# A convolution-attention and expert kernel: VectorE's operations interleaved within a mixing step, another order of all engines behind the last convolution, the last tile's gated rows in halves

## The chip, the cores and the metric

One core of a Trainium2 chip runs the kernel. The metric is the device time of one execution in microseconds, median of three. TensorE multiplies matrices, VectorE (DVE), ScalarE (ACT) and GpSimd (POOL) work elementwise, SyncE (SP) issues DMAs. Each engine runs its own list of instructions in order, and they are tied by semaphores.

## The reference

`x` is 16 x 128 x 256 float32. Two residual layers:

```
n   = layernorm(x)                                   # rows of 256, float32
kv  = n.reshape(B,16,8,1,256) * ctx.reshape(B,16,1,8,256)    # per head: all 8 x 8 pairs
y   = causal convolution of kv with k[head] along the last axis + kv * bias
x   = x + sum over i of y[:, :, i, j, :] * ctx[:, :, i, :]
n   = layernorm(x)
probs   = softmax(30 * tanh(n @ w_gate / 30))        # 8 experts, the best 2 kept
x   = x + sum over e of (silu(n @ w1[e]) * (n @ w3[e])) @ w2[e] * weight[e]
```

The tokens are 2048 rows of 256; each expert is 256 to 512 to 256.

## The kernel before

**Mixing, steps 0 to 15, one head each.** A step `t` handles head `t` for all 16 batches. The rows are transposed (`transpose_vc`, L1081), GpSimd multiplies all pairs (`products`, L474, two tiles `kv` of 128 x 1024, in two buffers by head), TensorE convolves by Toeplitz blocks (`conv(t, 0)` with 4 instructions of 512 columns, `conv(t, 1)` with 8), VectorE multiplies by ctx into `z` (`scale_by_c`) and sums over i into `mixT` (`sum_i`), TensorE transposes back into one half of `mix_ps` (`mix_rows`). The other half of `mix_ps` holds the bias term (`skip_rows`); VectorE multiplies it by ctx and adds x into `base` (`make_base`), adds `mix_ps` and `base` into the new row `xn` (`add_base`), and takes its moments (`moments`, `moments_end`).

VectorE's order in step `t` (L972): `scale_by_c(t,0)`, `sum_i(t,0)`, `add_base(t-1)`, `moments(t-1)`, `make_base(t)`, `moments_end(t-1)`, in steps 10, 11, 12 two or three operations of the first table of tiles, in even steps from 4 `choose` for a pair of heads (top 2 of 8 and the one-hot `hot`), in odd steps from 5 `place` (places in the experts' regions, `dest`), then `scale_by_c(t,1)`, `sum_i(t,1)`.

TensorE's order in step `t` (L1194): `conv(t,0)`, `transpose_vc(t+2)`, `skip_rows(t)`, `mix_rows(t-1)`, in even steps `logits`, in odd steps `rank`, `conv(t,1)`, in odd steps `transpose_rows` of a pair for the logits. In step 15 `rank` and the transposes of the first two tiles' rows stand ahead of `mix_rows(14)`.

GpSimd's in step `t` (L514): `products(t+1,0)`, in odd steps `powers` (the power -0.5 for both layernorms), `products(t+1,1)`, `skip_in(t+1)`, from step 6 `send(t-6)`: two indirect DMAs that scatter a head's rows, with weight and row number, into the regions of their experts in HBM. `send` waits for `dest` (VectorE, `place`), the weights (ScalarE, `weigh`) and the second copy of the rows (ScalarE, `copy_rows`). ScalarE takes the moments of the first layernorm (`stats`, from step to step for head `t+4`), normalises, copies out of PSUM, makes the rows. SyncE loads x and ctx, the weights of all experts, and stores `xn`.

**Experts.** 39 tiles of 128 rows. The first four (`EARLY`) hold rows of full regions known early, and are computed with plain float32 weights W13; every later tile uses weights and rows split into a high and a low part (three products each): ScalarE makes the high parts of an expert's weights in two halves (`high_chunks(e)`), VectorE the low ones (`low_chunks(e)`). A tile goes: `load_tile` (SyncE), `transpose_x` (TensorE), `take_xT` (ScalarE, high part or plain), `low_x` (VectorE, `xTl`), h1 and h3 (TensorE: `early_h1`, `early_h3`, or `late_h1`, `late_h3`), `gate` of ScalarE (silu) and `gate` of VectorE (`gated`), `transpose_g`, `take_gT` (VectorE), `times_w2` (TensorE), `weigh_y` (ScalarE, `ys`), `add` (GpSimd: an indirect DMA that adds the rows to the output). `meta` (VectorE) takes weights and row numbers out of the loaded block `xin` and waits for the addition four tiles back. Each addition waits until the one before has landed, and `weigh_y` until the one two tiles back has.

SyncE loads tile 4 only when all scatters and the fill blocks (`fill_behind`, by SyncE and ScalarE) have landed. From tile 6 on all engines run a loop over tiles with lags 0, 1 and 2. TensorE's body for `s`:

```
if now_h:
    late_h1(s - 1, 1 - q)
if now_x:
    transpose_x(s, q)
if now_y:
    transpose_g(s - 2, q)
if now_h:
    late_h3(s - 1, 1 - q)
if now_y:
    times_w2(s - 2, q)
```

The order between the last convolution and tile 6 is written out by hand on each engine.

## Time and profile before

| | |
|---|---|
| median of 3 runs | 351.21 us (350.45 to 351.31) |
| the profiled execution | 352.85 us |
| its span | 351.1 us |
| granted TensorE clock, mean | 0.989 |
| TensorE busy | 329.7 us (94%) |
| VectorE busy | 216.3 us (62%) |
| ScalarE busy | 143.0 us (41%) |
| GpSimd busy | 176.8 us (50%) |

A granted clock of 1 is TensorE's 2.4 GHz, 0.5 is 1.2 GHz. The busy time of TensorE contains matmuls in flight, whose ends are modelled, so it is above its work. Shares of the whole span mix the stages; the argument is made by stage. A row of a timeline gives the start, the length, engine, line, operation and operands; a bracket tells how long the engine had been idle before it, and what ended that.

### The profile page before, as it was taken

The page shows a single profiled execution, that of the slowest core. Times are in us where ns is not written, and L with a number is a line of the kernel's source. Part 1 is how long each engine was busy: PE and PEld are TensorE (multiplying, and loading weights), DVE is VectorE, ACT ScalarE, POOL GpSimd, SP SyncE. Part 2 cuts the span into 40 slices and gives each one's busy share as a digit, 9 for nine tenths or more (in the row PEclk, how much of TensorE's full clock was granted, in tenths as well). Part 3 has the DMA queues.
Part 4 walks back from the last instruction along what each step waited for, and adds up shares of the span by engine and source line. Part 5 has one row for each costly group of instructions (what it writes and reads, how often), then busy time and mean ns, then how long its engine had stood idle before and what let it go on. Part 6 is the DMA issues. An engine that isn't in the chain of part 4 may idle for free.

```text
span 351.1 us, 6415 instructions
## 1 busy us (share of the span) xinstructions
PE 329.7 (94%) x1495; PEld 236.1 (67%) x1496; DVE 216.3 (62%) x521; ACT 143.0 (41%) x384; POOL 176.8 (50%) x153
## 2 busy tenths in 40 slices
PE   7999999999889999887999999999999999999980
PEld 7454555545445555565888888888888888888860
DVE  5889999999998995775787234334324323432420
ACT  3466666747634227366552322322322232232220
POOL 5878588979998917643223323313322332332331
PEclk9999999999989999999999999999999999999997
DMA  5667878999967313742332333233133223213000
GB/s 174 155 132 215 258 227 208 278 283 312 327 238 240 92 46 122 220 73 45 55 62 35 59 60 47 40 60 58 27 60 59 36 44 60 48 33 60 4 0 0
DMA packets 37896, 39.99 MB, mean 114 GB/s; under 512 B 5360, under 2 KB 32752, under 8 KB 37872
## 3 DMA queue, kind: packets, MB, share of 16 engines
q1 hardware_dynamic: 29712, 30.36, 30.3%
q0 software_dynamic: 7152, 8.43, 14.5%
q10 hardware_dynamic: 1008, 0.92, 0.9%
q8 instruction: 10, 0.16, 0.2%
q14 instruction: 14, 0.11, 0.1%
HBM read 26.14 MB, written 16.56 MB: 122 GB/s over the span
## 4 chain that ended last, share of the span: by engine, by line
PE 67%; DVE 17%; issue 9%; ACT 2%; DMA 2%; POOLq 1%; DVEq 0%; POOL 0%; ACTq 0%
PE conv_ps L1238 27%; PE conv_ps L1108 9%; PE rank_ps L1285 8%; PE gate_ps L1285 8%; DVE z L804 8%; PE mix_ps L1274 4%; PE vc_ps L1156 2%; DVE mixT L810 2%; PE conv_ps L1216 2%; DVE mix_ps L832 1%; DVE xn L820 1%; ACT W13h L317 1%; PE conv_ps L1285 1%; PE gate_ps L1134 1%; DMA xr<-in_x_dram 1%
## 5 line engine op out<-in xcount | busy, mean ns | idle before, releaser
L533 POOL DMA_INDIRECT out_dram<-ys,idx x39 | 61.6, 1579 | 135.6 <-ACT ys L725 126.0
L1108 PE MATMUL conv_ps<-kv,toep 128*128 128x512 f32 x192 | 89.1, 607 | 0.1
L1025 DVE COPY gT<-mix_ps 128x512 f32<-128x512 f32 x35 | 24.2, 691 | 92.4 <-PE mix_ps L1274 92.4
L1238 PE MATMUL conv_ps<-W13h,xTh 128*128 (+1 forms) x140 | 63.9, 457 | 1.6 <-DVE xTl L1010 1.6
L480 POOL TENSOR_TENSOR kv<-vcT 128x1024 f32<-128x1024 f32 x30 | 58.5, 1962 | 9.0 <-PE conv_ps L1108 7.6
L1108 PEld LDWEIGHTS conv_ps<-kv,toep 128*128 128x128 f32 x192 | 35.3, 193 | 35.9 <-issue 35.5
L1238 PE MATMUL conv_ps<-W13h,xTl 128*128 (+1 forms) x140 | 55.2, 394 | 0.0
L1238 PE MATMUL conv_ps<-W13l,xTh 128*128 (+1 forms) x140 | 55.0, 393 | 0.0
L804 DVE TENSOR_TENSOR z<-conv_ps,vcT 128x1024 f32<-128x1024 f32 x32 | 38.9, 1217 | 2.5 <-PE conv_ps L1108 2.3
L810 DVE TENSOR_REDUCE mixT<-z 128x128 f32<-128x1024 f32 x32 | 39.0, 1220 | 1.1
L497 POOL DMA_INDIRECT regions<-rows,dest x32 | 31.7, 990 | 8.4 <-issue 7.4
L1285 PE MATMUL gate_ps<-W,gT 128*128 (+1 forms) x144 | 34.1, 380 | 0.9 <-DVE gT L1025 0.9
L1019 DVE TENSOR_TENSOR gated<-act,conv_ps 128x512 f32<-128x512 f32 x38 | 26.0, 686 | 10.7 <-issue 6.8
L1285 PE MATMUL rank_ps<-W,gT 128*128 (+1 forms) x136 | 32.1, 379 | 0.0
L1238 PEld LDWEIGHTS conv_ps<-W13h,xTh 128*128 128x128 f32 x140 | 26.4, 189 | 6.9 <-issue 2.0
L1285 PEld LDWEIGHTS gate_ps<-W,gT 128*128 128x128 f32 x144 | 27.1, 189 | 5.3 <-issue 1.1
L1238 PEld LDWEIGHTS conv_ps<-W13h,xTl 128*128 128x128 f32 x140 | 26.3, 188 | 6.1
L1238 PEld LDWEIGHTS conv_ps<-W13l,xTh 128*128 128x128 f32 x140 | 26.5, 189 | 3.8
L1285 PEld LDWEIGHTS rank_ps<-W,gT 128*128 128x128 f32 x136 | 25.8, 190 | 4.0
L725 ACT ACTIVATE ys<-gate_ps,wt 128x256 f32<-128x256 f32 x18 | 8.5, 474 | 48.5 <-PE gate_ps L1285 48.5
L705 ACT ACTIVATE xTh<-vc_ps 128x256 fp32r<-128x256 f32 x35 | 13.4, 382 | 33.3 <-PE vc_ps L1156 33.2
L725 ACT ACTIVATE ys<-rank_ps,wt 128x256 f32<-128x256 f32 x17 | 8.1, 474 | 44.5 <-PE rank_ps L1285 44.5
(176 smaller groups left out, 458.7 us busy)
## 6 DMA issues: line engine op xcount, KB each, us to landing
W<-in_L_ffn_w_dram SPq DMA_DIRECT2D x24, 512.0 KB, 6.1
xin<-regions SPq DMA_DIRECT2D x39, 129.0 KB, 2.5
kpad<-in_L_xattn_k_dram SPq DMA_DIRECT2D x16, 128.0 KB, 3.8
toep<-kpad SPq DMA_DIRECT2D x16, 128.0 KB, 3.7
out_dram<-xn SPq DMA_DIRECT2D x16, 128.0 KB, 4.4
xr<-in_x_dram SPq DMA_DIRECT2D x14, 128.0 KB, 4.4
cr<-in_ctx_dram SPq DMA_DIRECT2D x14, 128.0 KB, 4.3
regions<-filler SPq DMA_DIRECT2D x12, 129.0 KB, 3.4
```

The source lines that it names most:

```text
L480: pool.tensor_tensor(kv[:, h % 2, m], v.unsqueeze(2).to_broadcast([P, B, NH, NH]), c.unsqueeze(3).to_broadcast([P, B, NH, NH]), ALU.mult). ...
L497: pool.indirect_dma_start(out=regions, out_offset=bass.IndirectOffsetOnAxis(ap=dest[:, h % SLOTS, c:c + 1], axis=0), in_=rows[:, h % SLOTS ...
L533: pool.indirect_dma_start(out=out_rows, out_offset=bass.IndirectOffsetOnAxis(ap=idx[q4][:, :], axis=0), in_=ys[q][:, :], in_offset=None, b ...
L725: act.activation(ys[q][:, :], y[:, 0:L], ACT.Copy, scale=wt[:, q4, :]).then_inc(s_ys, 1)
L804: dve.tensor_tensor(z[:, m], conv_ps[m][:, :].rearrange("p (b j i) -> p b j i", b=B, j=NH), cb.unsqueeze(2).to_broadcast([P, B, NH, NH]), ...
L810: dve.tensor_reduce(mixT[:, h % 2, m, :], z[:, m].rearrange("p b j i -> p (b j) i"), AX.X, ALU.add).then_inc(s_mixT, 1)
L1019: dve.tensor_tensor(gated[:, r, :], act1[:, r, :], h3, ALU.mult).then_inc(s_gated, 1)
L1025: dve.tensor_copy(gT[:, q].rearrange("p m t -> p (m t)"), g).then_inc(s_gT, 1)
L1108: mm = pe.matmul(conv_ps[m][:, c * 512:(c + 1) * 512], toep[:, h % 3, (m - n) * P:(m - n + 1) * P], kv[:, h % 2, n].rearrange("p b j i -> ...
L1238: mm = pe.matmul(bank, x_part[:, r, m, :], w_part, start=(m == 0 and w_part is high and x_part is xTh), stop=(m == LB - 1 and x_part is xTl))
L1274: mm = pe.transpose(g[:, m * P:(m + 1) * P], gated[:, q, m * P:(m + 1) * P], ident[:, :])
L1285: mm = pe.matmul(y[:, 0:L], gT[:, q, m, :], W2[:, bass.ds(e, 1), m, :], start=(m == 0), stop=(m == KB - 1))
```

## The change

No arithmetic changes. In a mixing step VectorE's `add_base(t-1)` comes between `scale_by_c(t,0)` and `sum_i(t,0)`, the skip product is split from `make_base` and comes ahead of the moments, the end of `choose` (`mark`) and the end of `place` (`place_end`) come between `scale_by_c(t,1)` and `sum_i(t,1)`. In step 15 `place(5)` takes the room of the moments of head 14, which run behind the loop. Behind the last convolution the hand-written order of GpSimd, ScalarE, VectorE and TensorE changes. At the end, TensorE does the second-last tile's products with W2 before the last tile's h3, and the last tile is gated, transposed and copied in two halves.

```
@@ -535,8 +535,10 @@
...

+            for h in range(H - 6, H - 4):
+                send(h)
             powers(PAIRS - 1)
-            for h in range(H - 6, H):
+            for h in range(H - 4, H):
                 send(h)
@@ -729,8 +731,8 @@
...
             var2(PAIRS - 1)
+            weigh(PAIRS - 2)
             make_rows(PAIRS - 1)
-            weigh(PAIRS - 2)
             copy_rows(PAIRS - 1)
@@ -738,8 +740,8 @@
...
             gate(1, 1)
+            take_xT(3, 1)
             gate(2, 0)
-            take_xT(3, 1)
             fill_behind(act, SP_FILLS, E)
@@ -747,13 +749,13 @@
...
             high_chunks(act, 0)
+            high_chunks(act, 1)
             weigh_y(1, 1)
-            high_chunks(act, 1)
+            high_chunks(act, 2)
             weigh_y(2, 2)
-            high_chunks(act, 2)
             take_xT(4, 0)
+            high_chunks(act, 3)
             weigh_y(3, 3)
-            high_chunks(act, 3)
             take_xT(5, 1)
@@ -824,12 +826,14 @@
...

-            def make_base(h):
-
-                landed(dve, s_x, h)
+            def skip_times_c(h):
                 dve.wait_ge(s_skps, h + 1)
...
                 dve.tensor_tensor(mix_ps[:, SKIP], mix_ps[:, SKIP], cr[:, h % RING, :], ALU.mult).then_inc(s_skip, 1)
+
+            def make_base(h):
+
+                landed(dve, s_x, h)
                 dve.wait_ge(s_skip, h + 1)
@@ -850,6 +854,9 @@
...
                     dve.max_index(best_at[:, a, :], best[:, a, :], ex[:, a, :]).then_inc(s_best_at, 1)
+
+            def mark(p):
+
                 dve.wait_ge(s_best_at, 2 * p + 2)
@@ -859,7 +866,6 @@
...

-                s = 2 * p % SLOTS
                 dve.wait_ge(s_rankps, p + 1)
@@ -870,6 +876,9 @@
...
                 dve.tensor_reduce(destf[:, :, :], hpos[:, :, :, :], AX.X, ALU.add).then_inc(s_destf, 1)
+
+            def place_end(p):
+                s = 2 * p % SLOTS
                 dve.tensor_copy(after_pair(p), ranks(p)[:, 2, :]).then_inc(s_next, 1)
@@ -971,12 +980,18 @@
...
                 scale_by_c(t, 0)
-                sum_i(t, 0)
                 if t >= 1:
                     add_base(t - 1)
+                sum_i(t, 0)
+                skip_times_c(t)
+                if t == H - 1:
+                    place(PAIRS - 3)
+                elif t >= 1:
                     moments(t - 1)
                 make_base(t)
-                if t >= 1:
+                if t == H - 1:
+                    place_end(PAIRS - 3)
+                elif t >= 1:
                     moments_end(t - 1)
@@ -987,14 +1002,20 @@
...
                     choose((t - 4) // 2)
-                if t % 2 == 1 and t < H - 1 and is_pair((t - 5) // 2):
+                routed = t % 2 == 1 and t < H - 1 and is_pair((t - 5) // 2)
+                if routed:
                     place((t - 5) // 2)
+                scale_by_c(t, 1)
+                if t % 2 == 0 and is_pair((t - 4) // 2):
+                    mark((t - 4) // 2)
+                if routed:
+                    place_end((t - 5) // 2)
                     if t == 2 * EARLY_PAIR + 5:
...
                                           ALU.subtract).then_inc(s_setup, 1)
-                        dve.wait_ge(s_setup, 12)
-                scale_by_c(t, 1)
                 sum_i(t, 1)
+                if t == 2 * EARLY_PAIR + 5:
+                    dve.wait_ge(s_setup, 12)

@@ -1024,20 +1045,25 @@
...

-            place(PAIRS - 3)
+            moments(H - 2)
+            moments_end(H - 2)
             add_base(H - 1)
...
             choose(PAIRS - 2)
+            mark(PAIRS - 2)
             place(PAIRS - 2)
+            place_end(PAIRS - 2)
             done = [0]
...
             choose(PAIRS - 1)
+            mark(PAIRS - 1)
             place(PAIRS - 1)
+            place_end(PAIRS - 1)
             dve.wait_ge(s_next, PAIRS)
@@ -1053,17 +1079,41 @@
...
             take_gT(3, 1)
+            low_x(4, 0)
             low_chunks(dve, 1)
             meta(4, 0)
-            low_x(4, 0)
+            low_x(5, 1)
+            gate(4, 0)
             meta(5, 1)
-            low_x(5, 1)
             low_chunks(dve, 2)
-            gate(4, 0)
+
+            def halves(t):
+                return [t[:, a * (INNER // 2):(a + 1) * (INNER // 2)] for a in range(2)]
+
+            def gate_last(n, r):
+                dve.wait_ge(s_act, n + 1)
+                dve.wait_ge(s_h3, n + 1)
+                dve.wait_ge(s_gTps, n - 1)
+                for g, a, h3 in zip(halves(gated[:, r, :]), halves(act1[:, r, :]), halves(h3_bank[r])):
+                    dve.tensor_tensor(g, a, h3, ALU.mult).then_inc(s_gated, 1)
+
+            def take_gT_last(n, q):
+                dve.wait_ge(s_y, n - 1)
+                for a, bank in ((0, gT_bank), (1, xT_bank)):
+                    dve.wait_ge(s_gTps, n + 1 + a)
+                    dve.tensor_copy(gT[:, q, a * (KB // 2):(a + 1) * (KB // 2), :].rearrange("p m t -> p (m t)"),
+                                    bank[:, 0:INNER // 2]).then_inc(s_gT, 1)

...
                 now_meta, now_h, now_y = live
+                if isinstance(s, int) and s == TILES:
+                    take_gT(s - 2, q)
+                    gate_last(s - 1, 1 - q)
+                    return
+                if isinstance(s, int) and s == TILES + 1:
+                    take_gT_last(s - 2, q)
+                    return
                 if now_y:
@@ -1291,9 +1341,9 @@
...
             early_h1(0, 1)
+            early_h3(0, 0)
             mix_rows(H - 1)
             logits(PAIRS - 2)
-            early_h3(0, 0)
             early_h3(0, 1)
@@ -1308,11 +1358,11 @@
...
             early_h1(2, 1)
+            transpose_x(3, 1)
             pe.wait_ge(s_xn, H)
...
             transpose_g(0, 0)
-            transpose_x(3, 1)
             pe.wait_ge(s_dest, PAIRS)
@@ -1332,9 +1382,37 @@
...

+            def last_tile(n, q):
+
+                e = expert_of(n)
+                KH = KB // 2
+                for a, bank in ((0, gT_bank), (1, xT_bank)):
+                    pe.wait_ge(s_gated, n + 1 + a)
+                    pe.wait_ge(s_gT, n)
+                    for m in range(KH):
+                        mm = pe.transpose(bank[:, m * P:(m + 1) * P],
+                                          gated[:, q, (a * KH + m) * P:(a * KH + m + 1) * P], ident[:, :])
+                    mm.then_inc(s_gTps, 1)
+                pe.wait_ge(s_ys, n - 1)
+                for m in range(KB):
+                    if m % KH == 0:
+                        pe.wait_ge(s_gT, n + 1 + m // KH)
+                    mm = pe.matmul(y_bank[q][:, 0:L], gT[:, q, m, :], W2[:, bass.ds(e, 1), m, :],
+                                   start=(m == 0), stop=(m == KB - 1))
+                mm.then_inc(s_y, 1)
+
             def tile(s, q4, live):
...
                 now_x, now_h, now_y = live
+                if isinstance(s, int) and s == TILES:
+                    transpose_g(s - 2, q)
+                    late_h1(s - 1, 1 - q)
+                    times_w2(s - 2, q)
+                    late_h3(s - 1, 1 - q)
+                    return
+                if isinstance(s, int) and s == TILES + 1:
+                    last_tile(s - 2, q)
+                    return
                 if now_h:
...
```

## Rows read from the trace of the kernel before

**Rows 1.** Windows: stretch, length, busy us of PE, PEld, DVE, ACT, POOL; clock, DMA, GB/s.

```profile
0.00:127.10 127.10, 120.86 (x465) 66.59 (x467) 117.08 (x257) 70.00 (x232) 102.79 (x101) 0.99 0.76 219
127.10:168.00 40.90, 35.97 (x163) 23.45 (x162) 28.51 (x93) 22.54 (x46) 19.63 (x17) 1.00 0.43 106
168.00:338.20 170.20, 170.20 (x858) 144.25 (x857) 70.04 (x172) 49.54 (x104) 51.23 (x33) 1.00 0.28 46
```

**Rows 2.** Timeline of VectorE: start, length, line, operation, count, idle time before it and its end.

```profile
72.64 1.22 DVE L804 TENSOR_TENSOR z<-conv_ps,vcT 128x1024 f32<-128x1024 f32 x1
73.89 1.22 DVE L810 TENSOR_REDUCE mixT<-z 128x128 f32<-128x1024 f32 x1
75.03 1.22 DVE L804 TENSOR_TENSOR z<-conv_ps,vcT 128x1024 f32<-128x1024 f32 x1
...
77.41 0.41 DVE L820 TENSOR_TENSOR xn<-mix_ps,base 128x256 f32<-128x256 f32 x1
77.86 0.43 DVE L825 BATCH_NORM_STATS2 st<-xn 128x6 f32<-128x256 f32 x1
78.20 0.41 DVE L832 TENSOR_TENSOR mix_ps<-mix_ps,cr 128x256 f32<-128x256 f32 x1
78.65 0.42 DVE L834 TENSOR_TENSOR base<-mix_ps,xr 128x256 f32<-128x256 f32 x1
...
79.99 1.23 DVE L804 TENSOR_TENSOR z<-conv_ps,vcT 128x1024 f32<-128x1024 f32 x1
...
88.70 1.22 DVE L804 TENSOR_TENSOR z<-conv_ps,vcT 128x1024 f32<-128x1024 f32 x1
...
106.09 1.23 DVE L804 TENSOR_TENSOR z<-conv_ps,vcT 128x1024 f32<-128x1024 f32 x1 [0.98 <-PE conv_ps L1108]
```

**Rows 3.** Timeline of TensorE, steps 3 and 4 of the mixing.

```profile
32.16 3.60 PE L1108 MATMUL conv_ps<-kv,toep 128*128 128x512 f32 x8
...
38.84 0.96 PE L1134 MATMUL gate_ps<-wg,xT 128*128 128x8 f32 x8
39.65 5.40 PE L1108 MATMUL conv_ps<-kv,toep 128*128 128x512 f32 x12
```

**Rows 4.** Timeline of GpSimd, steps 11 and 12.

```profile
92.37 1.04 POOL L472 TENSOR_TENSOR rstd<-ve,neg_half 128x4 f32<-128x4 f32 x1 [0.35 <-ACT ve L561]
...
106.21 1.95 POOL L480 TENSOR_TENSOR kv<-vcT 128x1024 f32<-128x1024 f32 x1 [0.70 <-PE conv_ps L1108]
```

**Rows 5.** Timeline of ScalarE, the last row moments of an input.

```profile
90.50 0.42 ACT L553 ACTIVATE junk<-xr 128x256 f32<-128x256 f32 x1 [3.08 <-DMA xr<-in_x_dram]
```

**Rows 6.** Granted clock, one stretch of step 12.

```profile
101.60:105.00 3.40, 3.40 (x5) 1.31 (x4) 3.00 (x17) 0.30 (x2) 2.93 (x4) 0.54 0.24 71
```

**Rows 7.** Waits of TensorE, 127 to 168 us: total, times, longest.

```profile
PE conv_ps L1238 <- DVE xTl L1010: 1.6, 2, 1.4
PE vc_ps L1156 <- DMA xin<-regions: 0.9, 1, 0.9
PE mix_ps L1274 <- DVE gated L1019: 0.9, 1, 0.9
PE rank_ps L1216 <- ACT xTe L701: 0.7, 1, 0.7
```

**Rows 8.** Timeline of GpSimd behind the last convolution.

```profile
131.87 0.72 POOL L472 TENSOR_TENSOR rstd<-ve,neg_half 128x2 f32<-128x2 f32 x1 [7.70 <-ACT ve L594]
...
146.86 0.96 POOL L497 DMA_INDIRECT regions<-rows,dest  x1 [0.30 <-issue]
```

**Rows 9.** Timeline of TensorE, products with W2 of the last two tiles.

```profile
336.51 1.89 PE L1285 MATMUL rank_ps<-W,gT 128*128 x8
339.70 1.99 PE L1285 MATMUL gate_ps<-W,gT 128*128 x8 [0.87 <-DVE gT L1025]
```

**Rows 10.** Timeline of GpSimd, the last two additions.

```profile
339.79 1.55 POOL L533 DMA_INDIRECT out_dram<-ys,idx  x1 [3.38 <-ACT ys L725]
343.43 1.55 POOL L533 DMA_INDIRECT out_dram<-ys,idx  x1 [2.09 <-DMA out_dram<-ys,idx]
```

## The prediction

> **What bounds the kernel now.** I read the windows first [rows 1]. From 168.00 to 338.20 us TensorE is busy all the time: the experts' tiles there are its own products, and the change leaves their number and length alone. In 127.10 to 168.00 it is busy 35.97 of 40.90 us, so at most 4.9 us can be had by reordering. In the mixing VectorE is busiest by busy time less gaps (117.08 of 127.10 us), with GpSimd at 102.79 and TensorE at 120.86, whose matmul records include time in flight. Then the timelines. In step 9 VectorE's operations follow each other without a gap, and the next `z` starts after 7.35 us (72.64 to 79.99) [rows 2]. Step 10, with the table's operations, takes 8.71 (79.99 to 88.70). So VectorE's stream sets the end of these steps, but not alone: TensorE needs 7.49 us from one second convolution to the next where the step has logits and row transposes (32.16 to 39.65, no wait in between) [rows 3]; and GpSimd, from the start of one power to the end of its next first product, needs 13.84 - 0.70 + 1.95 = 15.1 us for two steps, 7.5 a step, once it also scatters rows [rows 4]. Around 65 to 97 us ScalarE twice waits some 3 us for an x block; the last of these ends at 90.50 [rows 5]. Last, the waits of TensorE behind the mixing [rows 7] and the ending [rows 9, 10].
>
> **Interleaving in the step.** An operation that waits for the one just before it starts later than one that does not: `z` to `mixT` is 73.89 - 72.64 = 1.25 us, `mixT` to `z`, of the same length, 75.03 - 73.89 = 1.14; `xn` to `st` is 0.45, `st` to the skip product 0.34, the skip product to `base` again 0.45 [rows 2]. So a broken dependence gives 0.11. Every step from 1 on breaks three (z to sum, xn to moments, skip product to base): 0.33. A step with routing breaks the second z to sum too, and the one in front of `mark` or of the destination copy: 0.2 more, 0.55 together. Nothing is added but order. The waits that `add_base` now meets behind `z` are for `mix_rows` of the step before, which is queued behind the two convolutions' transposes and the skip product; in step 9 `z` takes 1.22, and the four transposes, the skip product and the mix transposes behind the same convolution about 1.3 by my estimate from the 7.49 us, so it costs up to 0.1 when TensorE is late and nothing when VectorE is.
>
> What of this reaches the end? A loop stands beside it: second convolution (3.60), z (1.25), sum (1.22), two transposes and their semaphores (some 0.3), logits in even steps (39.65 - 38.84 = 0.81) or the ranks (some 0.15), next second convolution [rows 2, 3]. It gives 7.2 us for an even step and 6.5 for an odd one, in steps without routing 6.4. The plain steps took 7.35 odd (7.2 without the counts' extra) and about 7.4 even. Hence: steps 1 to 4: nothing. Odd steps 5, 7, 9, 13: to 6.6, 0.6 each, 2.4. Even plain steps 6, 8, 14: 0 to 0.1, I take 0. Steps 10 to 12, where VectorE has the table's work and TensorE waits for it: the whole 0.55, 1.6. Step 15: nothing (its first place and end-of-place take the room of the moments, which run behind the loop). Sum 4.0. Against it: GpSimd's 7.5 a step is longer than 6.9, and what it has in hand is the slack of two `kv` buffers; the x block that lands at 90.50 leads over ScalarE, GpSimd's power and ScalarE's rows to TensorE's row transposes before the first convolution of step 12, and with DMA engines full it comes perhaps 0.7 earlier, not 3. VectorE has 2.4 us of work of the step before as cover there, so I charge 0.6. Mixing: 3.4 us gained. Bounds: below 0 (everything held by supply), above 5.0 (4.0 and the clock: in 101.60 to 105.00 the granted clock was 0.54, near the 1.2 GHz level, after TensorE had idled for `mixT`, and `z` then waited 0.98 [rows 2, 6]; that may or may not recur).
>
> The Trainium skill, page "VectorE: DVE Perf Modes", section "The DRAIN you can't avoid", says that VectorE cannot gain by dropping semaphores between chained operations, since the next waits for the pipe anyway. By it the interleaving would be worth nothing. The rows differ: 1.25 against 1.14 [rows 2]. It is the first rival.
>
> **Order behind the last convolution.** TensorE's waits there are 1.6 for `xTl`, 0.9 for the block `xin`, 0.9 for `gated`, 0.7 for `xTe` [rows 7], and some 0.8 in small ones.
> - `send` of heads 10 and 11 ahead of the last power. GpSimd idles 7.70 us before that power, and the last scatter starts at 146.86 [rows 8]. The four DMAs need the destinations of pair 5, which step 15 now computes before its second z, and rows long written. A DMA costs 1.28 (from the power's end at 132.6 to the twelfth start at 146.86, eleven intervals and a little): four fit in 5.1 us before 131.87, so the power is not late. Eight are left; the last two heads need pair 7's destinations (about 140), so the last starts near 144: 2.8 earlier. SyncE waits for all scatters and fills before it loads tile 4; the fills, untouched, land at about 150, so the block comes about 2.3 earlier and the 0.9 goes.
> - `transpose_x(3)` before the h3 of tile 2 and `take_xT(3)` before `gate(2)`: the 0.7 goes; `gate(2)` is delayed by 0.4, beside TensorE's h3.
> - `early_h3(0,0)` before `mix_rows(15)`: 0.86 of work in a wait of 0.4; the logits come 0.3 later, TensorE's total falls by 0.4.
> - `weigh(6)` before `make_rows(7)`: 0.6 of ScalarE in its wait for the power; nothing.
> - High halves one earlier, each `weigh_y` behind one more (2.0 us): tile 1's result is delayed some 0.5, and the additions wait for each other's landing anyway. `take_xT(4)` no longer stands behind a fresh pair of high chunks. `low_x(4)` before low chunks 1, `low_x(5)` and `gate(4)` before `meta(5)` and low chunks 2 (2.35 us): the `gated` wait goes and the `xTl` wait falls to about 1.0, since `take_xT(5)` still stands behind `weigh_y(3)`, which needs the second addition landed. Then low chunks 2 stand in front of `take_gT(4)`: 0.4 new.
> - Rows of pair 7 depend on the power: where TensorE now comes 0.8 earlier to `transpose_rows(7)`, it waits 0.5.
>
> Sum: 0.9 + 0.7 + 0.4 + 0.9 + 0.6 + 0.6 (small waits moved under work) - 0.9 = 3.2. Bounds: 1.0 (fills or the landed addition hold everything) and 4.9.
>
> **Last tile.** The second-last tile's products with W2 move ahead of the last tile's h3 (six matmuls, 1.4 us), so its addition starts 1.4 earlier. Before, the last addition waited for that landing: 3.64 behind it [rows 10]. Now its own path counts. From the end of the W2 products (336.51 + 1.89 = 338.40) to the addition's start: 339.79 - 338.40 = 1.39. The last tile's W2 products end at 341.69 [rows 9]. Its h3 ends 1.7 later than before, and halves let gate, transposes and copy overlap, about 1.7 less; so 341.69 again, and the addition starts at 343.08 in place of 343.43 [rows 10]. Gain 0.35, bounds -0.5 and 1.4.
>
> **Sum.** 3.4 + 3.2 + 0.4 = 7.0. The profiled execution took 352.85 us (span 351.1): 345.85. It stands 1.64 above the median of 351.21, so 344.2 for the median.
>
> **Rivals.**
> - The chained order costs nothing and interleaving gives nothing (the page's rule). For: the page. Against: the two kinds of pairs above. Then 351.21 - 3.6 = 347.6. Chance 0.06.
> - Supply holds the mixing: GpSimd's 15.1 for two steps, or the x blocks. For: 3.08 us of wait [rows 5], DMA engines full. Against: GpSimd still waits 0.70 for a convolution [rows 4]. Mixing gives 1: 346.6. Chance 0.16.
> - The tail of the mixing gains little, as fills and additions landed set tile 4 and 5: second part 1.0, 346.4. Chance 0.08.
> - Slower: `add_base`, now in front of the sum, waits in each step for `mix_rows`. Before, 1.13 us of sum covered it. If transposes of xhat come late, every step pays the wait w, and the sum and the second z stand behind it in the queue. Against 0.25 gained a step on average, the mixing loses from w = 0.25 on; the whole loses from w = 0.5 in 15 steps; at w = 0.8 it is 15 x 0.8 - 7 = 5 slower: 356. For: TensorE's order. Against: 0.1 by my estimate. Chance 0.05.
> - My forecast: 0.65.
>
> 0.3% (1.05 us) is about what a measurement can tell. The first three rivals and the forecast lie faster, together 0.95, but for the part of the second and third where both go wrong together (0.07), which lies within 0.3%. Faster 0.88, same 0.07, slower 0.05. The likeliest case's own range is 342.0 to 346.0. To hold 8 in 10: down to 341.5 (mixing 5.0 and the rest 4.7), up to 348.0 (supply holding and the transition at half).
>
> **What would show it.** `z` to the next operation 1.13 instead of 1.25; odd steps near 6.6, even near 7.2, step 10 near 8.1; `add_base` without idle time before it. The last scatter some 3 us earlier against the last `z`; no wait for `xTe`, `xin` or `gated`; one wait for `xTl` of about 1. The last two additions about 4.7 us apart (343.08 against 339.79 - 1.4 = 338.39), the second waiting for its own `ys`. Wrong if VectorE idles for `mix_ps`, if GpSimd no longer waits for TensorE and the convolutions wait for `kv`, or if TensorE's clock falls more often.

## The result and the profile after

The changed kernel takes 345.78 us, median of five runs (345.33 to 347.69), against 350.83 for the kernel before (350.45 to 351.31, five runs). The ratio is 0.9864, with a 95% interval of 0.9837 to 0.9891 (written in brackets from here on): 5.05 us faster, where 7.0 were forecast and 344.2 for the median. The profiled execution took 347.69 (span 345.9) against 352.85 (351.1): 5.16 less, and this is the difference that the traces can divide.

Windows of the changed kernel, cut where the last `z` and tile 6 now begin; columns as in [rows 1].

```profile
0.00:125.50 125.50, 119.78 (x465) 66.32 (x467) 113.39 (x260) 69.98 (x232) 102.73 (x101) 0.99 0.76 223
125.50:163.00 37.50, 35.50 (x165) 23.68 (x164) 27.94 (x89) 22.78 (x46) 18.61 (x17) 1.00 0.44 110
163.00:333.00 170.00, 170.00 (x857) 143.71 (x855) 69.35 (x171) 50.01 (x105) 51.23 (x33) 1.00 0.28 46
```

| part | before | after | gain | forecast |
|---|---|---|---|---|
| to the last `z`, of step 15 | 127.10 | 125.50 | 1.60 | 3.4 |
| from there to tile 6's first product | 40.94 | 37.21 | 3.73 | 3.2 |
| from there to the last addition's start | 175.39 | 175.56 | -0.17 | 0.35 |
| sum | | | 5.16 | 7.0 |

VectorE, steps 8 and 9 of the changed kernel (start, length, line, operation, idle time before). It answers to [rows 2].

```profile
72.04 1.23 DVE L806 TENSOR_TENSOR z<-conv_ps,vcT 128x1024 f32<-128x1024 f32 x1 [0.69 <-PE conv_ps L1158]
...
73.30 1.22 DVE L812 TENSOR_REDUCE mixT<-z 128x128 f32<-128x1024 f32 x1
74.44 1.22 DVE L806 TENSOR_TENSOR z<-conv_ps,vcT 128x1024 f32<-128x1024 f32 x1
75.57 0.41 DVE L822 TENSOR_TENSOR xn<-mix_ps,base 128x256 f32<-128x256 f32 x1
75.90 1.21 DVE L812 TENSOR_REDUCE mixT<-z 128x128 f32<-128x1024 f32 x1
77.03 0.42 DVE L832 TENSOR_TENSOR mix_ps<-mix_ps,cr 128x256 f32<-128x256 f32 x1
77.36 0.42 DVE L827 BATCH_NORM_STATS2 st<-xn 128x6 f32<-128x256 f32 x1
77.69 0.41 DVE L838 TENSOR_TENSOR base<-mix_ps,xr 128x256 f32<-128x256 f32 x1
...
78.73 1.23 DVE L806 TENSOR_TENSOR z<-conv_ps,vcT 128x1024 f32<-128x1024 f32 x1
```

From start to start, `z` to `xn` is 1.13, the sum to the skip product 1.13, the skip product to `st` 0.33, `st` to `base` 0.33. Each broken pair is 0.11 to 0.12 shorter, as forecast, and `xn` has no idle time before it. Step 9 takes 6.69 us (72.04 to 78.73), before 7.35. The even step ahead of it, step 8, shows the other limit: its second `z` (72.04) waits 0.69 for a convolution of TensorE. TensorE in steps 7 to 9, the counterpart of [rows 3]:

```profile
60.75 3.68 PE L1158 MATMUL conv_ps<-kv,toep 128*128 128x512 f32 x8
64.27 0.60 PE L1176 MATMUL gate_ps<-ident,rows 128*128 128x128 f32 x4
64.71 1.88 PE L1158 MATMUL conv_ps<-kv,toep 128*128 128x512 f32 x4
...
68.33 5.40 PE L1158 MATMUL conv_ps<-kv,toep 128*128 128x512 f32 x12
```

From 60.75 to 68.33, with no gap, are 7.58 us of TensorE's own work. Before, no second `z` of steps 5 to 11 shows a wait for a convolution: there VectorE was the last to be ready.

Steps between the second `z` of one head and of the next, us (step t ends with `z` of head t):

| | 1 to 4 | 5 | 6 | 7 | 8 | 9 | 10 | 11 | 12 | 13 | 14 | 15 |
|---|---|---|---|---|---|---|---|---|---|---|---|---|
| before | 27.75 | 7.19 | 7.38 | 7.17 | 7.53 | 7.35 | 8.71 | 8.37 | 9.02 | 7.19 | 7.38 | 6.44 |
| after | 27.75 | 6.68 | 7.58 | 6.68 | 7.57 | 6.69 | 9.05 | 8.19 | 9.05 | 6.68 | 7.35 | 6.45 |

The odd plain steps gave 2.17. The steps with the table's operations, 10 to 12, gave nothing: 26.29 for 26.10. VectorE in steps 10 and 11 of the changed kernel (step 11 starts at 87.78):

```profile
85.01 1.28 DVE L897 TENSOR_SCALAR full_s<-cnt_a 1x8 int32<-1x8 int32 x1
86.33 0.62 DVE L898 TENSOR_TENSOR_SCAN upto<-one_row,full_s 1x8 f32<-1x8 f32 x1
...
93.81 1.15 DVE L904 TENSOR_TENSOR past<-tile_f,upto 1x32 f32<-1x32 f32 x1
```

GpSimd, the same stretch (count 2 is two operations in a row):

```profile
82.38 3.86 POOL L480 TENSOR_TENSOR kv<-vcT 128x1024 f32<-128x1024 f32 x2
86.19 0.72 POOL L490 TENSOR_TENSOR u<-xhat,cr 128x256 f32<-128x256 f32 x1
...
94.21 0.72 POOL L490 TENSOR_TENSOR u<-xhat,cr 128x256 f32<-128x256 f32 x1
```

And VectorE before, step 10:

```profile
86.45 0.55 DVE L888 TENSOR_SCALAR full_s<-cnt_a 1x8 int32<-1x8 int32 x1
87.03 0.62 DVE L889 TENSOR_TENSOR_SCAN upto<-one_row,full_s 1x8 f32<-1x8 f32 x1
```

Operations on eight elements take 1.28 and 0.62, and each ends 0.04 to 0.05 after an elementwise operation of GpSimd: `full_s` at 86.29 (GpSimd's products end at 86.24), `upto` at 86.95 (`u` ends at 86.91). VectorE now comes to `full_s` 1.44 earlier, its end comes only 0.71 earlier (before, 87.00), as the end of GpSimd's products does. The same holds for `past` in step 11: it ends at 94.96, 0.03 after `u` (94.93). Together, `full_s`, `upto`, `past` and the operation behind it, `past_n`, take 3.23 us in the changed kernel and took 2.06 before, 1.17 less, about what the new order was to give in steps 10 and 11 (twice 0.55).

Step 12 is another case. There the table's two operations take 0.12 and 0.17, and the second `z` waits for TensorE, whose granted clock is at its lower level, 1.2 GHz (0.57 over 100 to 104 us, 0.50 over 100 to 102). VectorE and TensorE in the changed kernel, and TensorE in a second profile of the same kernel at full clock (`e9_after_again`, below):

```profile
105.02 1.23 DVE L806 TENSOR_TENSOR z<-conv_ps,vcT 128x1024 f32<-128x1024 f32 x1 [1.66 <-PE conv_ps L1158]
```

```profile
99.60 7.09 PE L1158 MATMUL conv_ps<-kv,toep 128*128 128x512 f32 x12
```

```profile
100.11 5.40 PE L1158 MATMUL conv_ps<-kv,toep 128*128 128x512 f32 x12
```

Before, that wait was 0.98 [rows 2]. It grew by 0.68, more than the 0.55 that VectorE came earlier.

Behind the mixing, the waits of TensorE (total, times, longest), where [rows 7] had 1.6, 0.9, 0.9 and 0.7:

```profile
PE gate_ps L1176 <- ACT rows L610: 1.0, 1, 1.0
PE vc_ps L1206 <- DMA xin<-regions: 0.4, 1, 0.4
PE gate_ps L1335 <- DVE gT L1046: 0.4, 1, 0.4
PE conv_ps L1266 <- ACT ys L727: 0.2, 1, 0.2
```

GpSimd there, first and last of the twelve scatters and the power between them; it answers to [rows 8]. The power has no idle time before it: the four early scatters now hold it.

```profile
126.31 0.95 POOL L497 DMA_INDIRECT regions<-rows,dest  x1 [3.20 <-DVE dest L886]
...
131.08 0.72 POOL L472 TENSOR_TENSOR rstd<-ve,neg_half 128x2 f32<-128x2 f32 x1
...
143.46 0.96 POOL L497 DMA_INDIRECT regions<-rows,dest  x1 [0.30 <-issue]
```

The ending, TensorE first (with [rows 9]) and then GpSimd's last two additions (with [rows 10]):

```profile
329.82 1.89 PE L1335 MATMUL rank_ps<-W,gT 128*128 x8
...
333.67 0.44 PE L1393 MATMUL mix_ps<-ident,gated 128*128 128x128 f32 x2 [0.57 <-DVE gated L1098]
...
334.88 1.99 PE L1400 MATMUL gate_ps<-W,gT 128*128 x8 [0.45 <-DVE gT L1104]
```

```profile
333.21 1.55 POOL L533 DMA_INDIRECT out_dram<-ys,idx  x1 [2.11 <-DMA out_dram<-ys,idx]
338.27 1.55 POOL L533 DMA_INDIRECT out_dram<-ys,idx  x1 [3.51 <-ACT ys L727]
```

### The profile page after: what moved, and what is told of

Its sections match the earlier page's. It is cut to its first block, busy times and chain, and to the rows that moved or that the text cites. A ratio compares the mean times of both kernels' runs of the same rounds, so it can differ in the third digit from the quotient of the medians.

```text
span 345.9 us, 6433 instructions
## 1 busy us (share of the span) xinstructions
PE 328.1 (95%) x1495; PEld 235.6 (68%) x1496; DVE 212.3 (61%) x523; ACT 143.2 (41%) x384; POOL 175.7 (51%) x153
## 4 chain that ended last, share of the span: by engine, by line
PE 79%; DVE 6%; DMA 5%; issue 3%; SPq 2%; ACT 2%; POOL 1%; POOLq 1%; DVEq 0%; ACTq 0%
PE conv_ps L1288 27%; PE conv_ps L1158 19%; PE gate_ps L1335 9%; PE rank_ps L1335 8%; PE mix_ps L1324 4%; DMA xr<-in_x_dram 3%; PE vc_ps L1206 2%; PE mix_ps L1147 2%; PE conv_ps L1266 1%; PE vc_ps L1137 1%; PE mix_ps L1168 1%; PE gate_ps L1184 1%; DVE mixT L812 1%; DMA regions<-filler 1%; PE gate_ps L1176 1%
## 5 line engine op out<-in xcount | busy, mean ns | idle before, releaser
L533 POOL DMA_INDIRECT out_dram<-ys,idx x39 | 60.6, 1555 | 134.8 <-ACT ys L727 100.3
L1046 DVE COPY gT<-mix_ps 128x512 f32<-128x512 f32 x34 | 23.5, 691 | 88.6 <-PE mix_ps L1324 88.6
L1335 PE MATMUL gate_ps<-W,gT 128*128 (+1 forms) x136 | 32.2, 380 | 0.4 <-DVE gT L1046 0.4
L1040 DVE TENSOR_TENSOR gated<-act,conv_ps 128x512 f32<-128x512 f32 x37 | 25.3, 686 | 9.5 <-issue 7.4
L1335 PEld LDWEIGHTS gate_ps<-W,gT 128*128 128x128 f32 x136 | 25.6, 189 | 4.8 <-DVE gT L1046 0.8
```

The source lines that it names most:

```text
L533: pool.indirect_dma_start(out=out_rows, out_offset=bass.IndirectOffsetOnAxis(ap=idx[q4][:, :], axis=0), in_=ys[q][:, :], in_offset=None, b ...
L1040: dve.tensor_tensor(gated[:, r, :], act1[:, r, :], h3, ALU.mult).then_inc(s_gated, 1)
L1046: dve.tensor_copy(gT[:, q].rearrange("p m t -> p (m t)"), g).then_inc(s_gT, 1)
L1335: mm = pe.matmul(y[:, 0:L], gT[:, q, m, :], W2[:, bass.ds(e, 1), m, :], start=(m == 0), stop=(m == KB - 1))
```

## The experiments

Four kernels ran on each of three chips; a ratio is against the kernel before on the same chip (medians there 353.22, 352.55 and 352.59). Diffs are cut to their core.

**One part at a time.** `e1_interleave_only` has only the new order within the steps and step 15:

```
 before: scale_by_c, sum_i, add_base, moments, make_base, ...
 e1:     scale_by_c, add_base, sum_i, skip_times_c, moments, make_base, ...
```

> The kernel before with only the interleaving within a mixing step (and its consequences in step 15). Theory A, from the trace after (last z starts 1.6 us earlier: 125.50 against 127.10): 1.3 to 1.9 us faster than before. Theory B, the step bought nothing by itself and the mixing's gain is drift: within 0.5 us of before. My prediction's own term was 3.4.

Measured: 350.90, 0.9935 [0.9911, 0.9960], 2.3 us. Odd steps 6.68, even 7.57, as in the change; step 10 takes 9.74. The interval is 1.4 to 3.1 us and holds the 1.3 to 1.9 expected from the trace only at its lower end; the forecast's own 3.4 lies outside it. In its profile step 12 has 7.34 instead of 9.05, for the clock did not fall there (below). That the new order gives nothing is refuted.

`e2_behind_only` has only the order behind the last convolution:

```
+            for h in range(H - 6, H - 4):
+                send(h)                     # ahead of the last powers
...
-            meta(5, 1)
-            low_chunks(dve, 2)
+            meta(5, 1)                      # behind low_x(5) and gate(4)
+            low_chunks(dve, 2)
```

> The kernel before with only the other order behind the last convolution (GpSimd, ScalarE, VectorE, TensorE), old steps, old ending. Theory A (TensorE's waits go; in the trace after 3.7 us between the last z and tile 6): 3.0 to 4.0 us faster, a little less than in the full change, since pair 5's destinations come only behind the loop here and the early scatters of heads 10 and 11 start some 4 us later. Theory B (the early scatters are the whole of it and need step 15's new place): under 2 us.

Measured: 355.65, 1.0064 [1.0039, 1.0090]: slower, which neither theory had. GpSimd in its trace:

```profile
130.62 0.95 POOL L497 DMA_INDIRECT regions<-rows,dest  x1 [6.57 <-DVE dest L879]
...
135.40 0.72 POOL L472 TENSOR_TENSOR rstd<-ve,neg_half 128x2 f32<-128x2 f32 x1
...
147.25 0.96 POOL L497 DMA_INDIRECT regions<-rows,dest  x1 [6.10 <-DVE dest L879]
```

Without step 15's new place for pair 5, its destinations come late, and the four scatters hold the power behind them (135.40 against 131.87 [rows 8]); TensorE then waits 4.2 for rows, and right behind that wait its granted clock falls:

```profile
138.00:146.00 8.00, 8.00 (x28) 4.48 (x27) 1.39 (x11) 4.39 (x11) 2.54 (x3) 0.57 0.17 62
```

By an estimate from this row, 8.00 us at 0.57 hold 3.4 us more than the same work at 1.00 would, which stands beside the 4.2 of waiting. All six executions of e2 have a mean granted clock of 0.980 or 0.981; those of the kernel before on that chip have 0.983 to 0.994. The forecast had costed the four scatters in front of the power at nothing because step 15 computes the destinations early. Without that they cost more than they give.

`e3_tail_only` has only the last tile's form; `e4_old_tail` is the whole change without it. The same lines are added to before in e3 and taken from the change in e4, on VectorE and TensorE:

```
                 if isinstance(s, int) and s == TILES:
                     take_gT(s - 2, q)
                     gate_last(s - 1, 1 - q)
...
                 if isinstance(s, int) and s == TILES:
                     transpose_g(s - 2, q)
                     late_h1(s - 1, 1 - q)
                     times_w2(s - 2, q)
                     late_h3(s - 1, 1 - q)
                     return
                 if isinstance(s, int) and s == TILES + 1:
                     last_tile(s - 2, q)
```

> The kernel before with only the new ending: the second-last tile's products with W2 before the last tile's h3, last tile in halves. Theory A, from the trace after, where the last addition starts 0.17 us later against the last h1 of tile 6 than before: 0.1 to 0.3 us slower. Theory B (my prediction's term): 0.35 us faster. Both are near what five rounds can tell; the profile's last rows decide.

> The changed kernel with the old ending. Theory A: 0.1 to 0.3 us faster than the change (345.78), so 345.5 or so; theory B: 0.35 slower than the change. If the parts add up, this run's gain over before is the sum of the first two runs' gains, about 5.2 us.

Measured: e3 352.86, 1.0004 [0.9982, 1.0026]; e4 347.73, 0.9837 [0.9807, 0.9867]. The new ending is worth nothing that can be told. In e4's trace the last two additions start at 334.68 and 338.33, in the changed kernel at 333.21 and 338.27: the first one's 1.47 does not reach the second.

**The early scatters.** `e5_late_sends` is the change with the scatters of heads 10 and 11 behind the power again, `e6_behind_late_sends` is e2 with the same edit.

```
-            for h in range(H - 6, H - 4):
-                send(h)
             powers(PAIRS - 1)
-            for h in range(H - 4, H):
+            for h in range(H - 6, H):
                 send(h)
```

> The changed kernel, but with the scatters of heads 10 and 11 behind the last power again, as before. Theory A (they fill GpSimd's idle time and bring the block of tile 4 earlier): the last scatter starts about 146.5 in place of 143.5, TensorE waits some 2.5 us for the block of tile 4 in place of 0.4, and the gain over before shrinks from 1.4% to about 0.8% (2 us lost). Theory B (the fills and the weights set tile 4 anyway): within 0.5 us of the change.

> The kernel before with the new order behind the last convolution except for the early scatters: old steps, old ending. Theory A (in the run with the early scatters and old steps the power stood 4.7 us behind four scatters that waited for pair 5's destinations, and TensorE waited 4.2 us for the rows): without them the loss goes and 1.0 to 2.5 us are gained over before. Theory B (another of the moves is what slows): still slower than before.

Measured: e5 347.93, 0.9872 [0.9832, 0.9913]; e6 348.88, 0.9907 [0.9877, 0.9937]. In e5's trace TensorE waits 2.6 for the block `xin` (0.4 in the change), as theory A has it, and the span is 347.1 against 345.9; but the ratio, forecast at about 0.8% faster, doesn't tell it from the change. e5 also shows what the early scatters cost:

```profile
130.05 0.72 POOL L472 TENSOR_TENSOR rstd<-ve,neg_half 128x2 f32<-128x2 f32 x1 [7.16 <-ACT ve L594]
```

Its power starts 4.76 behind the last `z` (125.29), as before the change (4.77); in the change it starts 5.58 behind, 0.8 later, and TensorE's wait of 1.0 for pair 7's rows is not in the list of e5's waits. e6 gains 3.3 us, more than the 1.0 to 2.5 expected, where e2 lost 2.3 (both by their ratios, on two chips): the early scatters, with the fall of the clock behind them, were all of e2's loss. e6's ten executions are of two kinds, six at 348.04 to 349.20 with a mean granted clock of 0.990 to 0.994, four at 350.55 to 351.82 with 0.981 to 0.986; its profile is of the second kind. So the parts don't add. Interleaving alone gives 0.65%, the order behind alone loses 0.64%, and both together (e4) give 1.63%.

**The table's steps.** SBUF is the core's working memory, PSUM the memory that TensorE writes its results to. `e7_table_psum` puts three small operands into PSUM, so that `full_s`, `upto` and `past` no longer have all their operands in SBUF. GpSimd is left alone.

```
+        cnt_a = rank_ps[0:1, 8 * E:9 * E].bitcast(I32)
+        one_a, upto_a = [rank_ps[0:1, c * E:(c + 1) * E] for c in (9, 10)]
```

> The changed kernel with one operand each of three of the first table's operations on VectorE (the full counts, their running sum, the comparison) in PSUM in place of SBUF; the fourth (past_n) keeps both operands in SBUF. Theory A: these tiny operations last until GpSimd's running elementwise operation ends, because both read through one SBUF port; in the profile after, full_s took 1.28 and past 1.15 us and ended within 0.05 of the end of a product of GpSimd. Then the first three take 0.1 to 0.25 us, past_n may still take 0.2 to 2, step 10 takes 7.6 to 8.0 in place of 9.05, and the whole is 0.5 to 1.5 us faster than the change. Theory B: something else stretches them (their instructions arrive late): no change in their lengths.

Measured: 346.71, 0.9843 [0.9817, 0.9869]. VectorE in its trace:

```profile
84.68 0.12 DVE L900 TENSOR_SCALAR full_s<-rank_ps 1x8 int32<-1x8 int32 x1
84.83 0.17 DVE L901 TENSOR_TENSOR_SCAN rank_ps<-rank_ps,full_s 1x8 f32<-1x8 f32 x1
...
92.31 0.14 DVE L908 TENSOR_TENSOR past<-tile_f,rank_ps 1x32 f32<-1x32 f32 x1
```

while GpSimd's products run just as before:

```profile
81.93 3.87 POOL L482 TENSOR_TENSOR kv<-vcT 128x1024 f32<-128x1024 f32 x2
```

1.28 and 0.62 became 0.12 and 0.17 with a product of GpSimd still running beside them (to 85.80): for `full_s` and `upto` the cause is shown. For `past`, 1.15 became 0.14, but no product ran beside it this time; GpSimd was at its power (91.56 to 92.60). In `e4_old_tail`, where `past` still has both operands in SBUF, it fell beside the power too and took 0.15. VectorE and GpSimd there:

```profile
94.05 0.15 DVE L904 TENSOR_TENSOR past<-tile_f,upto 1x32 f32<-1x32 f32 x1
```

```profile
93.35 1.04 POOL L472 TENSOR_TENSOR rstd<-ve,neg_half 128x4 f32<-128x4 f32 x1 [1.81 <-ACT ve L563]
```

So what held these operations was GpSimd's products and `u`, and not its power. Steps 10 and 11 of e7 took 7.72 and 7.21, 2.31 less than in the change. By the ratios the total gained 0.2%, with intervals that overlap, where 0.5 to 1.5 us were expected, for step 12 took 9.22 and began with a new wait of TensorE:

```profile
94.21 0.66 PE L1180 MATMUL gate_ps<-ident,rows 128*128 128x128 f32 x4 [1.32 <-ACT rows L612]
```

**The clock.** In the profile of the change the granted clock falls in step 12; the first row (columns as in [rows 1]) is the change, the second the same kernel again, `e9_after_again`, on the third chip.

```profile
100.00:104.00 4.00, 4.00 (x7) 1.58 (x6) 3.13 (x15) 0.51 (x3) 3.53 (x4) 0.57 0.37 124
```

```profile
100.00:104.00 4.00, 4.00 (x12) 1.91 (x12) 3.82 (x18) 0.70 (x4) 3.69 (x4) 1.00 0.49 173
```

`e8_fill_clock` repeats the skip product's matmul five times in steps 11 and 12, to keep TensorE busy in its wait for `mixT`.

```
+                for _ in range(5 if h in (11, 12) else 1):
+                    mm = pe.matmul(mix_ps[:, SKIP], skip_mat[:, h % 2, :], u[:, h % 2, :], start=True, stop=True)
```

> The changed kernel, with the skip product of steps 11 and 12 written five times over in place of once (same result): four times 0.21 us more of TensorE's work in each step, at the place where TensorE waits 1.05 and 1.09 us for mixT. Theory A: the fall of TensorE's granted clock to 1.2 GHz in step 12 comes with that idle time; with it filled, the stretch of 3.4 us at half clock goes, z in step 12 waits under 0.3 in place of 1.66 us, and the runs come out at the low end of the change's spread, 0.5 to 1.5 us under its median. Theory B: the fall has nothing to do with it, and the added work costs 0 to 0.5 us.

> The changed kernel once more, so that the other three runs stand beside it on one chip. 1.2% to 1.6% faster than before. If the stretch of half clock in step 12 is not bound to the program, this profile may show it or not; without it the last z starts near 124.9 in place of 125.50.

Measured: e8 346.92, 0.9849 [0.9820, 0.9877], no fall; e9 347.52, 0.9863 [0.9844, 0.9881], no fall either. So e8 decides nothing. The length of TensorE's wait for `mixT` doesn't tell the two cases apart either: in e9 TensorE waited 1.06 and 0.97 in steps 11 and 12, in the change 1.05 and 1.09. What e9 gives is the price: same kernel, step 12 in 7.34 instead of 9.05, 1.7 us. At the last `z` only 1.2 of it is left (124.31 for 125.50), because step 10 took 0.6 more in e9 (9.64 for 9.05), where TensorE waited 0.75 for rows instead of 0.17. Of the profiles here, those of before, the change, e3, e5 and e6 show the fall in step 12, those of e1, e4 and e7 to e12 don't; e2's shows none in step 12, where it took 7.96, and the one behind the mixing that is shown above; e6's has a second one at 156 to 160 us (0.58), behind a wait of 2.0 for `xin`, while e5 waited 2.6 there and kept 1.00. The forecast left the fall in step 12 open in its upper bound.

**The even steps.** If TensorE's own 7.58 sets them, a doubled skip product must show in them in full, and before the change hardly in the odd ones. `e10_after_skip_twice` and `e11_before_skip_twice`:

```
+                for _ in range(2):
                     mm = pe.matmul(mix_ps[:, SKIP], skip_mat[:, h % 2, :], u[:, h % 2, :], start=True, stop=True)
```

> The changed kernel with every skip product of the mixing written twice (same result): 0.21 us more of TensorE's work a step. Theory A (after the change TensorE's own work of 7.5 us sets the even steps): each even routing step grows by about 0.2, odd ones by under 0.1, the last z starts 1.0 to 1.5 us later than in the change. Theory B (VectorE still sets the steps, or x blocks and GpSimd do): under 0.4 us.

> The kernel before with the same doubling. Theory A (there VectorE sets the routing steps, and TensorE has 0.6 us to spare in a pair of them): only step 4 and little in steps 1 to 3 grow, the last z starts 0.3 to 0.5 us later. Theory B: as much later as in the changed kernel.

Measured: e10 348.96, 0.9899 [0.9882, 0.9916]; e11 354.30, 1.0050 [1.0034, 1.0066]. The expectation had the size of the extra product wrong: a float32 product is two instructions, and the row shows what two products take:

```profile
63.02 1.03 PE L1148 MATMUL mix_ps<-u,skip_mat 128*128 128x256 f32 x4
```

1.03 against 0.60, 0.43 more in a step. In the changed kernel steps 6 and 8 went from 7.57 to 8.00, all 0.43; odd ones from 6.68 to 6.91, 0.23; step 14, from 7.35 to 7.57, took only 0.22 of it. Before the change even steps grew by 0.35 in step 6, 0.20 in step 8 and nothing in step 14, odd ones 5, 7, 9 and 13 by 0.02 at most. Steps 1 to 4 grew by 1.32 in both kernels, where e11 expected little in steps 1 to 3: there TensorE set the steps before the change as well. So step lengths bear out that TensorE sets steps 6 and 8, and step 14 only in part. The totals don't separate the two kernels: 0.36% against e9 after, 0.50% before, for steps 10 to 12 gave back 1.5 in e10 (23.53 against 25.06 in e9), 1.6 of it in step 10 (8.01 against 9.64), and 2.3 in e11 (23.80 against 26.10). VectorE came later in step 10, and GpSimd's products were over (e10):

```profile
89.11 0.27 DVE L897 TENSOR_SCALAR full_s<-cnt_a 1x8 int32<-1x8 int32 x1
89.41 0.16 DVE L898 TENSOR_TENSOR_SCAN upto<-one_row,full_s 1x8 f32<-1x8 f32 x1
```

**The best of it.** `e12_best`: e7's operands and the old ending, that is the two lines shown for e7, and the lines shown for e4 taken out.

> The changed kernel with the table's operands in PSUM and the old ending. Sum of the parts: the old ending gives 0.1 to 0.4 us, the operands 0.5 to 1.5 us over the change; 1.6% to 2.0% faster than before.

Measured: 345.98, 0.9823 [0.9804, 0.9841], the lowest ratio of all and within the 1.6% to 2.0% expected. It is 0.4% under the change on the same chip (0.9863 [0.9844, 0.9881]), and the intervals just fail to touch; against the change's first measurement they overlap. It is limited in step 12 as e7 was; ScalarE and TensorE in its trace:

```profile
89.74 0.42 ACT L557 ACTIVATE junk<-xr 128x256 f32<-128x256 f32 x1 [4.68 <-DMA xr<-in_x_dram]
```

```profile
94.26 0.66 PE L1173 MATMUL gate_ps<-ident,rows 128*128 128x128 f32 x4 [1.43 <-ACT rows L612]
```

The wait of ScalarE for the x block ended at 90.50 before [rows 5], at 89.31 in the change, at 89.69 in e7 and at 89.74 here. ScalarE waits for it 4.68 instead of 2.59 us, and it comes no sooner. That TensorE's rows hang on it is the order of the program (moments, power, rows); no run here moves the block itself. In e4, with the steps of the change, it came at 91.48, and TensorE waited 1.38 for rows with no help from e7's edit.

## Why the prediction was right, and where it wasn't

The time lies in the range, inside the likeliest case's own 342.0 to 346.0 by 0.2 us. It is 1.6 above the 344.2 forecast, and nearer to the 346.6 and 346.4 of two rivals; the gain is 5.05 for 7.0. That it is inside is in part luck: the mixing fell 1.8 short, and the order behind it gave 0.5 more than forecast. By its steps:

- **The broken waits, right.** 0.11 forecast for each, 0.11 to 0.12 measured. The new order within the steps alone is worth 0.65% (e1). The Trainium skill, page "VectorE: DVE Perf Modes", section "The DRAIN you can't avoid", has it that a semaphore between chained operations costs nothing extra. Here an operation that waits for the one just in front starts 0.11 to 0.12 later than one that doesn't, and the measurement decides for these operations.
- **Odd plain steps, right.** 6.6 forecast, 6.68 measured; 2.4 forecast, 2.17 measured.
- **Even plain steps, wrong by 0.2 in all.** The forecast gave the loop 7.2 and kept 7.4. They took 7.58, 7.57 and 7.35. TensorE's 7.49 without a wait stood in [rows 3] and was, at 7.58, the bound of steps 6 and 8 (e10).
- **Steps 10 to 12, the step that failed.** The sum had "the whole 0.55, 1.6" there; measured -0.2, and step 10 took 9.05 where 8.1 was to show it. The argument was that VectorE has the table's work and TensorE waits for it. Both are so in steps 10 and 11, but part of the table's time was a wait inside the instruction for GpSimd's elementwise operations, and coming earlier lengthened it: `full_s` 1.28 for 0.55, the four operations 3.23 for 2.06. That ate the 1.1 of these two steps; e7 took most of the wait out, and they were 2.31 shorter. The third 0.55, of step 12, failed otherwise: there `z` waited 1.66 for TensorE, whose convolution took 7.09 at the lower clock, and not for VectorE's own work. The Trainium skill, page "SBUF — State Buffer", section "Who interferes with whom", says that a VectorE instruction in a 2-port mode, or with two SBUF inputs beside a GpSimd instruction that reads SBUF, contends with GpSimd for a shared pair of ports, and that the one that issues first has it for its whole instruction. The traces agree with it beside the products and `u`, with 0.03 to 0.07 from GpSimd's end to VectorE's. Beside the power they don't: `past` took 0.15 there (e4).
- **Supply, 0.6 charged: right in kind, uneven in effect.** In the profile of the change it shows as 0.17 in step 10 and nothing in step 12. In two other profiles with these steps, e1 and e9, TensorE waited 0.86 and 0.75 for rows in step 10, and in e4 1.38 in step 12. With the table's steps shortened it took 1.3 to 1.4 in step 12 (e7, e12), the place that the forecast named. GpSimd's 15.1 for two steps was right as well (power to power 76.20 to 91.27, never idle) and was covered by its slack.
- **The mixing's sum.** 3.4 forecast, 1.6 measured. The 1.8 is the table's 1.8, odd steps 0.2, even 0.2, the first `z` 0.2 later (11.92 for 11.75), less the 0.6 charged. The fall of the clock is in both profiles and lengthens step 12 in both, so it is no part of the difference by itself.
- **Behind the convolution, near in sum, 0.5 low.** 3.2 forecast, 3.73 measured. The `xTe` and `gated` waits are gone, 0.4 before `take_gT(4)` is as forecast. The wait for `xTl`, expected at 1.0, is gone too; the one for `xin` kept 0.4, and pair 7's rows took 1.0 for 0.5. Two of its terms were missed inside that. The last scatter starts at 143.46, which looks like the "near 144" forecast; but the last `z` is 1.6 earlier too, and from there it is 17.96 for 19.76, 1.8 earlier for "some 3": GpSimd waited 1.43 and 1.60 for the destinations of the later pairs. And the power, "not late" in the forecast, comes 0.8 late from the last `z` (5.58, in e5 4.76), because the first early scatter starts only at 126.31, after 3.20 of waiting for its destinations; pair 7's rows are late by it. The sum is within 0.5 because misses on both sides nearly cancel, and that part is luck.
- **The last tile, wrong in sign.** 0.35 forecast, -0.17 measured. Landing no longer holds the last addition, as said, which is worth 0.34 (3.73 from the W2 products' start to the addition before, 3.39 after). But the last tile's W2 products were to start where they had; from tile 6's first product they start at 172.17 for 171.66, 0.5 later. Halving didn't hide all of the gate, transposes and copy: waits of 0.57 for `gated` and 0.45 for `gT` are left. e3 and e4 agree that no gain can be told.
- **The rivals.** `add_base` idle for `mix_ps` appears once in the mixing, 0.2 in step 1; the slower case didn't come. Fills holding the transition didn't come either. Supply did not hold the mixing at a gain of 1, but in single profiles it cost 0.8 to 1.4, as said.

Not settled: what makes the clock fall in step 12 in one execution and not in another, and when the x block lands (89.31 to 91.48 in these profiles). Not tried: moving GpSimd's products instead of VectorE's operands.

## What to carry to other kernels

An operation that takes far longer than its size may be waiting inside, and then a reorder in front of it gives nothing: look for what ends just before it does, on any engine, before counting its time as work. Where an engine has a stretch without a gap that is as long as the step, that number is the step's floor, however well the others are arranged. Parts of a reorder can need one another: the same four scatters cost some 5.6 us (e2 against e6, -2.3 and 3.3, with the fall of the clock that followed) where their destinations came late, and where they came early they still held the power back by 0.8 for what they gave at `xin`. Compare a time behind a stage with that stage's end, not with the start of the program.

## What the runs showed of the hardware

- VectorE operations of 8 to 32 elements with all operands in SBUF took up to 1.28 us beside GpSimd's products and `u` and ended 0.03 to 0.07 after them, before the change and after it; with an operand in PSUM two of them took 0.12 and 0.17 beside a product (e7). Beside GpSimd's power one with both operands in SBUF took 0.15 (e4).
- Between equal neighbours on VectorE, a dependence with its semaphore costs 0.11 (1.25 against 1.14 from start to start, 128x1024 [rows 2]).
- One kernel's granted clock from 100 to 104 us was 0.57 in one execution and 1.00 in another (e9), worth 1.7 us in its step. Behind a wait of 4.2 it was 0.57 for 8 us (e2); behind one of 2.6 it stayed at 1.00 (e5).
- A second float32 product of 128x256 added 0.43 on TensorE, as two instructions (1.03 against 0.60, e10).
